# Adjacency bound from row sums on ScalarE in the first sweep, bins read back in 24 pieces, last stores waited for later

## What was changed

The 64 adjacency reads move from the second sweep into the first, one a slot, into two buffers made of the tiles of `bias_rz` and `bias_n`, which are not loaded yet. ScalarE passes over each with Abs and accumulates its row sum, where VectorE took the maximum. `largest` then holds, for each partition and graph, the sum over the two rows of 256 in place of the largest value; all that follows from it is as it was. The biases are read only once all 64 matrices have been seen. The two 3 MB reads of bins become 24 reads of 256 KB, one a unit, at u = 10 to 33. The sum for the message bias moves from u = 8 to u = 20, and its scratch row into `front`. The late read of the first `x_normed` tile is issued at u = 56 and no longer waits for the last y stores; those are waited for at the start of SyncE's program in the gate loop.

```diff
-        math_row = sb("math_row", [P, D])
-        y_stored = [sem(f"y_stored{i}") for i in range(3)]
+        y_stored = early.y_stored
+        math_row = front[:, 4864:4864 + 2 * D].bitcast(F32)
+        adj_in = [w[n][:, :] for n in ("bias_rz", "bias_n")]
-        ADJ_AT = [0] + [1] * 10 + [2] * 14 + [1] * 6 + [2] * 10
...
             # SyncE
-                def load_bins(g):
-                    sp.wait_ge(main_done, HALF_UNITS * (groups - 1 + g))
-                    sp.wait_ge(xb_stored[g], 16 * XB_PARTS)
-                    lo = X_AT[g]
-                    sp.dma_start(big[:, lo:lo + X_SET], xb_d[g]).then_inc(xb_loaded[g], 16)
+                def load_bins(g, k):
+                    if k == 0:
+                        sp.wait_ge(main_done, HALF_UNITS * (groups - 1 + g))
+                        sp.wait_ge(xb_stored[g], 16 * XB_PARTS)
+                    part = X_SET // XB_PARTS
+                    lo = X_AT[g] + k * part
+                    sp.dma_start(big[:, lo:lo + part], xb_d[g][:, k * part:(k + 1) * part]).then_inc(xb_loaded[g], 16)
+                def load_adj(j):
+                    if j >= 2:
+                        sp.wait_ge(adj_seen, j - 1)
+                    sp.dma_start(adj_in[j % 2], adj_d[j]).then_inc(adj_loaded[j % 2], 16)
                 for q in range(SLOTS):
                     if q + 2 < graphs:
                         load_x(q + 2)
+                    if q < graphs:
+                        load_adj(q)
...
-                def load_adj(j):
-                    if j < 2:
-                        sp.wait_ge(xhat_done, graphs)
-                    else:
-                        sp.wait_ge(adj_seen, j - 1)
-                    sp.dma_start(xin[:, j % 2, :, :].rearrange("p h d -> p (h d)"), adj_d[j]).then_inc(adj_loaded[j % 2], 16)
-                load_bins(0)
+                sp.wait_ge(adj_seen, graphs)
                 load_biases()
                 for u, m in enumerate(range(first - HALF_UNITS, len(MAIN))):
                     if u < HALF_UNITS:
                         load_filters(u)
                     store_y(m)
-                    if u == HALF_UNITS - 1:
-                        load_bins(1)
-                    for j in adj_steps(u + 1):
-                        load_adj(j)
+                    if 10 <= u < 34:
+                        load_bins((u - 10) // XB_PARTS, (u - 10) % XB_PARTS)
...
-                    if u == 42:
-                        sp.wait_ge(adj_seen, graphs)
+                    if u == 40:
                         sp.dma_start(bias_hh, a["b_hh"][0:2 * D].partition_broadcast(P)).then_inc(bias_loaded, 16)
...
-                for i in range(3):
-                    sp.wait_ge(y_stored[i], 16 * (len(MAIN) // 3))
-                early.load_late(sp)
+                    if u == 56:
+                        sp.wait_ge(weights_low, len(PARTS))
+                        early.load_late(sp)
             # ScalarE
+                def adj_sum(j):
+                    act.wait_ge(adj_loaded[j % 2], 16 * (j // 2 + 1))
+                    act.activation(adj_in[j % 2], adj_in[j % 2], ACT.Abs,
+                                   accum_out=largest[:, j:j + 1]).then_inc(adj_seen, 1)
                     if unit_at(q, 2) is not None:
                         split_y(unit_at(q, 2))
+                    if 0 <= q - 1 < graphs:
+                        adj_sum(q - 1)
                     if 1 <= q < HALF_UNITS:
                         negate(q)
             # VectorE
-                def adj_max(j):
-                    dve.wait_ge(adj_loaded[j % 2], 16 * (j // 2 + 1))
-                    dve.tensor_reduce(largest[:, j:j + 1], xin[:, j % 2, :, :].rearrange("p h d -> p (h d)"), axis=AXIS.X,
-                                      op=ALU.max, apply_absolute_value=True).then_inc(adj_seen, 1)
...
                     split_y(m)
-                    for j in adj_steps(u):
-                        adj_max(j)
...
-                    if u == 8:
+                    if u == 20:
                         bias_sum()
             # TensorE
                         if half == 1 and g < 2 and u == 0:
-                            pe.wait_ge(xb_loaded[g], 16)
+                            pe.wait_ge(xb_loaded[g], 16 * XB_PARTS)
         # gate loop, SyncE
             def _(sp):
+                for i in range(3):
+                    sp.wait_ge(early.y_stored[i], 16 * (2 * HALF_UNITS * graphs // GROUP // 3))
```

More of the change, by code:

```diff
@@ L595, in sides_ps @@
             return bank.bitcast(BF16)[:, 0:4 * P]
-        ADJ_AT = [0] + [1] * 10 + [2] * 14 + [1] * 6 + [2] * 10
-        ADJ_FROM = [sum(ADJ_AT[:u]) for u in range(len(ADJ_AT) + 1)]
         SQUARES = ((raw_ih[:, 0:1536], 0), (raw_ih[:, 1536:3072], 1536), (raw_hh, 3072), (raw[:, 4608:6144], 4608))
-        def adj_steps(u):
-            return range(ADJ_FROM[u], ADJ_FROM[u + 1]) if 0 <= u < len(ADJ_AT) else ()
         def quads(u):
@@ L1371, in __init__ @@
         self.pairs_loaded = two("pairs_loaded")
+        self.y_stored = [ctx.enter_context(nc.semaphore(f"y_stored{i}")) for i in range(3)]
         self.inv_loaded = ctx.enter_context(nc.semaphore("inv_loaded"))
```

## What the kernel has to compute

```python
# layer 0
h = relu(layernorm(x))
c = relu(bn1(conv1d(h.T, conv1_w)))                 # 1 tap
conv = relu(bn2(conv1d(c, conv2_w, pad=8)) + h.T).T # 17 taps, 256 -> 256
s = h @ w_se.T + b_se                               # 3 values per node
A = exp(-|s_n - s_m|^2) * adj
nmp = A @ relu(h @ w_msg.T + b_msg)
gi = concat(conv, nmp) @ w_ih.T + b_ih;  gh = h @ w_hh.T + b_hh
r, z = sigmoid(gi_rz + gh_rz);  n = tanh(gi_n + r * gh_n)
x = x + (1 - z) * n + z * h
# layer 1
h = relu(layernorm(x))
x = x + relu(h @ W[:256] + (adj @ h) @ W[256:] + bias)
```

## Where the time went without the edit

| | |
|---|---|
| median of 3 runs | 1932.36 us (1928.71 to 1933.15) |
| profiled execution, its own time | 1935.05 us |
| its span | 1932.8 us |
| TensorE matmul busy | 1785.4 us (92%) |
| VectorE busy | 1531.6 us (79%) |
| ScalarE busy | 841.0 us (44%) |
| GpSimd busy | 439.1 us (23%) |
| DMA, mean over the span | 127 GB/s |
| maxima of the adjacency, VectorE | 64 x 685 ns, between 416.0 and 573.5 us |

### One profiled run, no edit

The page is one execution under the profiler, slowest core; times in us unless marked ns, Lnnn a source line. Parts: engine busy times, 40 slices in busy tenths (PEclk is TensorE's granted clock), DMA queues, the critical chain, the costliest instruction groups (busy, mean ns, idle before and its releaser), DMA issues.

```text
span 1932.8 us, 36810 instructions
## 1 busy us (share of the span) xinstructions
PE 1785.4 (92%) x12477; PEld 1167.3 (60%) x12478; DVE 1531.6 (79%) x3386; ACT 841.0 (44%) x1489; POOL 439.1 (23%) x616
## 2 busy tenths in 40 slices
PE   2778999977779999999999999999999999999997
PEld 1566777732334666666666666666666666666664
DVE  4899999944544788888888888888888888888886
ACT  3664544432233444444444444444444444444442
POOL 3521111100001222222222222222222222222221
PEclk9899999998989999999999999999999999999998
DMA  6376676578684223222232222322223222232320
GB/s 190 108 277 231 220 267 201 193 261 278 190 276 138 76 73 100 79 90 90 72 103 77 91 89 72 103 76 94 86 72 106 74 96 84 73 106 72 97 83 17
DMA packets 172018, 245.55 MB, mean 127 GB/s; under 512 B 14428, under 2 KB 110675, under 8 KB 171210
## 3 DMA queue, kind: packets, MB, share of 16 engines
q1 hardware_dynamic: 171960, 244.81, 38.6%
HBM read 154.57 MB, written 90.18 MB: 127 GB/s over the span
## 4 chain that ended last, share of the span: by engine, by line
PE 36%; DVE 23%; ACT 5%; issue 4%; DVEq 1%; POOL 0%; POOLq 0%
PE ps_rz L1557 16%; PE ps_l L1557 12%; PE ps_n L1557 6%; ACT big L1702 2%; ACT big L1597 2%; DVE big L1693 2%; DVE big L1592 2%; DVE big L1627 2%; DVE big L1649 2%; DVE big L1601 2%; DVE big L1584 2%; DVE big L1736 2%; DVE big L1710 1%; PE ps_d L1771 1%; DVE big L1740 1%
## 5 line engine op out<-in xcount | busy, mean ns | idle before, releaser
L1557 PE MATMUL ps_rz<-big 128*128 128x512 f16 x2304 | 561.2, 380 | 12.0 <-DVE big L1649 9.6
L1557 PEld LDWEIGHTS ps_rz<-big 128*128 128x128 f16 x2304 | 220.1, 98 | 223.5 <-DVE big L1649 20.8
L1271 PE MATMUL m_ps<-big 128*128 128x512 f16 (+1 forms) x1152 | 280.9, 384 | 45.4 <-DVE ysb L1034 42.9
L1557 PE MATMUL ps_n<-big 128*128 128x256 f16 x2304 | 314.3, 273 | 0.0
L1557 PEld LDWEIGHTS ps_n<-big 128*128 128x128 f16 x2304 | 225.2, 98 | 94.6
L1557 PE MATMUL ps_l<-big 128*128 128x512 f16 (+1 forms) x1536 | 273.1, 328 | 2.9 <-DVE big L1806 1.5
L1727 POOL TENSOR_TENSOR big<-big 128x256 f32<-128x256 f32 x128 | 97.5, 761 | 671.1 <-ACT big L1720 671.1
L1702 ACT ACTIVATE big<-big,w_scale 128x512 f32<-128x512 f32 x128 | 92.0, 719 | 287.0 <-DVE big L1693 287.0
L1271 PEld LDWEIGHTS m_ps<-big 128*128 128x128 f16 x1152 | 112.2, 100 | 159.7 <-DVE ysb L1034 56.0
L1557 PEld LDWEIGHTS ps_l<-big 128*128 128x128 f16 x1536 | 150.1, 98 | 91.9 <-issue 2.7
L1557 PE MATMUL ps_b<-big 128*128 128x256 f16 x1536 | 190.3, 274 | 1.5 <-DVE big L1627 1.5
(11 more groups left out here) (239 smaller groups left out, 2874.4 us busy)
## 6 DMA issues: line engine op xcount, KB each, us to landing
spectra<-ysb SPq DMA_DIRECT2D x96, 256.0 KB, 2.6
big<-spectra SPq DMA_DIRECT2D x64, 384.0 KB, 3.4
xin<-in_x SPq DMA_DIRECT2D x64, 256.0 KB, 3.2
x_normed<-front SPq DMA_DIRECT2D x64, 256.0 KB, 3.4
h_turned<-front SPq DMA_DIRECT2D x64, 256.0 KB, 2.5
xin<-in_adj SPq DMA_DIRECT2D x64, 256.0 KB, 3.1
big<-h_turned SPq DMA_DIRECT2D x64, 256.0 KB, 3.2
big<-in_adj SPq DMA_DIRECT2D x64, 256.0 KB, 3.6
```

The lines of the kernel that those rows point to most:

```text
L1271: last = pe.matmul(dest, x_, w_, start=n == 0, stop=n == 11, skip_group_check=True)
L1557: last = pe.matmul(dest, stationary(dl), moving(wl), start=start and n == 0, stop=stop and n == 2, **kw)
```

## Measured

Change in run time: -3.1%.

The changed kernel takes 1871.47 us (median of 4 runs, 1867.43 to 1875.17); the kernel before took 1930.53 us beside it. The ratio is 0.9693, 95% interval 0.9668 to 0.9718: about 59 us less.

The account below looks back on a forecast made before the run. The prediction took TensorE to bind the second sweep once freed of the adjacency, and VectorE the first. From 1932 us it took 50, added 7 and took 1, giving 1888, stated as 1890 us, range 1874 to 1908.

Parts of the forecast that it names:

- TensorE is starved there, and at most 60 us can go.: Second sweep: TensorE should bind but waits; 226 us now, about 165 us at its own pace, so at most 60 us go.
- the 165 of the prediction: Second sweep: about 165 us for 720 main and 86 small matmuls at 0.21 us each.
- About 10 us stay for the first 12 units, which read filters and store y near 300 GB/s.: Second sweep, first 12 units: about 10 us of the 60 remain, leaving a gain of about 50 us.
- The term of 10 us: Second sweep: the allowance of about 10 us left for the first 12 units, at 768 KB in some 2.6 us.
- The first sweep pays 7 us.: First sweep: ScalarE takes one more pass and the queue 256 KB more per slot; 7 us allowed as cost.
- The slack of a few tenths: First sweep: with the added pass, ScalarE's next split ends within a few tenths of a us of where VectorE wants it.
- strongest adverse case: First sweep: late adjacency tiles delay ScalarE, VectorE stands 1 us or more a slot; about 1945 us; slower had chance 0.04.
- Waiting later for the last stores saves about 1 us.: After the second sweep: waiting for the last stores in the next stage saves about 1 us.
- the forecast's sum of 1888 us: Whole kernel: 1932 - 50 + 7 - 1 = 1888 us, stated as 1890 us.
- 0.6 us had been estimated for the pass: First sweep: ScalarE's added pass over each adjacency tile, estimated at 0.6 us from its neighbours.

## Afterwards

### Why the prediction was right in direction and missed in size

**The main cause, shown.** The kernel became 59 us faster because the second sweep, from the split of its first unit to that of its last, fell from 220.5 to 160.6 us. TensorE had waited 42.9 us there for VectorE's y split; now it waits 0.8 us. Its 1152 main matmuls also take 268.3 us in all for 280.9. The granted clock, which was 0.82 from 410 to 416 us and 0.86 from 416 to 470 us, is now 1.00 through the sweep. These two, and a wait of 4.3 us for VectorE ahead of the small 128x128 matmuls near u = 31, make 59 of the 60 us. VectorE was late because its program held, ahead of each split, up to two maxima of adjacency reads that had two buffers. A read took 3.0 us from issue to landing and its maximum 0.7 us; with two reads a unit and two buffers that is 3.7 us a unit, and 3.8 us were measured, where a unit of matmuls is 2.59 us. With four buffers and the same bytes and maxima, the rest of the change left out and only the message bias sum moved later, the sweep fell to 189.2 us and the kernel took 1902.6 us. So the round trip of read, maximum and next read was 31 of the 60 us.

The Trainium skill, TensorE: Matmul & The Clock Gate, in "Wait — 56ns, not 53.3ns?", gives 215.7 ns from start to start for back-to-back matmuls of 512 columns once the array is warm, at 2.4 GHz. The trace agrees, at a granted clock of 1.00: 12 of them are 2.59 us, and the splits come 2.59 us apart.

**Where the other 29 us were.** With four buffers alone, the gaps left between splits were 14.5, 11.0 and 12.0 us, at the two bin reads of 3 MB and at the reads of the weights (3 MB in four commands). A bin read took 11 us to land in the one queue, and what was issued after it landed after it. Splitting the bin reads gave 2.3 us of sweep with the old chain in place, 8.2 us beside four buffers, and 9.5 us once the adjacency was gone. In that last case, with the bins whole and the adjacency already moved, the first large read cost 7.6 us and the second about 2.5 us. Four buffers and split reads together, with the adjacency still in this sweep, came to 1893.1 us; the last 20 us needed the adjacency out of it, and some 6 of them were TensorE's stop at the weights' reads, which stayed until then. These parts are not additive, so no fixed share belongs to the bins.

**"TensorE is starved there, and at most 60 us can go."** Right: 60.0 us went. The pace was read from the one stretch before in which nothing starved TensorE, 195 matmuls in 41 us, and that is what the whole sweep became. The closeness of the figure has some luck in it: 720 main and 86 small matmuls at 0.21 us are 169 us and not the 165 of the prediction, which would leave 57 us. Counted with its first unit, as the prediction did, the sweep takes 163 us; the small matmuls cost less than the main ones.

**"About 10 us stay for the first 12 units, which read filters and store y near 300 GB/s."** This is the step that failed. The term of 10 us measured nothing: those units took 31.1 us, 12 times 2.59 us. One of them was late by 2.4 us and the next three caught up, on the buffers between the engines. The row from 410 to 420 us has 405 GB/s with TensorE busy all 10 us. The 264 to 349 GB/s that the stalled kernel showed from 394 to 470 us was no ceiling for a kernel whose queue is not held up, and units that ask for some 300 GB/s lost nothing.

**"The first sweep pays 7 us."** Right in kind, twice too large: from the second slot to the thirteenth it took 52.3 us for 48.8, so 3.5 us, and the 51 slots behind them took 248.8 for 249.2 us, nothing more. The cause was not the DMA engines, busy 0.95 to 0.97 in these slots: in the changed kernel with full reads and a sum over 64 of the 512 columns, all but one of these slots fell back to 4.43 us from 4.79. It was ScalarE's order, where the pass of 0.7 us stands with the 1.05 us negation ahead of the next split, in just those slots that have a negation. The slack of a few tenths that the prediction named absorbed the pass in all others. Its strongest adverse case, late adjacency tiles in the first sweep, did not occur: no wait of ScalarE for them shows.

**"Waiting later for the last stores saves about 1 us."** Right in kind: from the last split to the gate loop's first add it is 3.85 us for 6.70, 2.9 us less. The profile before has the last issue of the sweep behind the y stores, and GpSimd in the next stage behind it:

```profile
622.54 0.34 SPq L1383 DMA_DIRECT2D big<-x_normed  x1
623.28 0.10 POOL L1859 MEMSET big<- 128x2 f32 x1 [22.02 <-POOLq L691]
```

Four other kernels that kept the old place of this wait show 6.6 to 6.7 us, two more that have the new one 3.85 and 4.19 us. No kernel had this wait moved alone, so the cause is argued and not shown.

**What the sum lacked.** The stage from the gate loop's first add to the end, whose program is the same but for that wait at its head, is 4.4 us shorter. The last section has more; its cause stays open.

With what was measured in place of what was assumed, the sum is 1932.8 - 60.0 + 3.5 - 2.9 - 4.4 = 1869.0 us, beside a span of 1868.8. The terms are read from the same two traces, so this shows where the time went and proves no cause. Of the 19 us by which the forecast's sum of 1888 us lies above this span, 10 are the first 12 units, 3.5 the first sweep, about 2 the last stores and about 4 the gate loop.

### What to carry to other kernels

When an engine that must release the bottleneck also consumes reads of its own in program order, compute the round trip: landing plus use, times reads a unit, over the number of buffers. If that is more than a unit of the bottleneck, more buffers or another place for the reads come first: here two more buffers took 31.4 us off the sweep, and cutting the bytes to a quarter, with the old two buffers, took 21.3 us off it. Do not take the traffic of a stalled stretch as the limit of the DMA engines, and split large background reads only after the chain that waits behind them is dealt with, or the gain will not show.

### What the runs showed of the hardware that was not expected

- Landing time and speed can part. With four adjacency buffers the median landing of these reads from 450 to 550 us was 4.4 to 4.5 us for 3.0 before, and the kernel was 1.7% faster.
- The Trainium skill, SBUF — State Buffer, in "The DMA setup-cost knee", fits a DMA's time as about 2 us plus its bytes over 436 GB/s: 2.15 us for 64 KB, 2.6 us for 256 KB, 9.2 us for 3 MB, as estimates by that page. The traces have 2.0 us, 3.0 us and 11.1 us under load. The same section advises, for DMA-bound transfers, the largest single one; here the two reads of 3 MB were worse than 24 of 256 KB, by 9.5 us of sweep, since what counted was what stood in the queue behind them.
- An activation with an accumulated output shows a second instruction, the read of the accumulator, of 0.20 us; together they took 0.72 us, from 114.08 to 114.80 us, where 0.6 us had been estimated for the pass.
- With the DMA engines busy 0.95 to 0.97 over the first slots of the changed kernel, VectorE waited 0.6 us in all for x from 84 to 395 us. A read of x was issued at 113.52 us for a use at 119.79, and landed in a median of 4.0 us.
- In the gate loop VectorE's bias adds into the r and z sums of the first graph and of the last lay 1262.6 to 1262.8 us apart in all five kernels that keep the adjacency in the second sweep (with two or four buffers, whole or split bins) and 1259.1 to 1259.3 us in all three that moved it. The longer loop is not evenly slower: of every two graphs one takes 20.05 us and the next 20.17, where the shorter loop takes 20.05 us for nearly all. That is 3.3 of the 4.4 us; the rest lies behind the last graph, where single executions differ by about as much. Bins, buffers and the length of the sum are ruled out; what is left (the adjacency's own place, the moved wait, the freed tile, the order of instructions and semaphores) was not tried.
